# Attention scores with more than 64 contracted rows, probabilities as the stationary operand, no filler matmul in the step

### What does this kernel compute?

```python
B, T, C = x.shape                       # 4, 256, 256
q, k, v = split(h @ w_atten.T)          # h: layer norm of x, modulated; 16 heads of 16
q, k = rope(q), rope(k)
att = softmax(where(causal, q @ k.T / sqrt(16), -inf))
x = x + ga * ((att @ v) @ w_proj.T)
h = modulated_layernorm(x)
y = sum over the 2 best of 8 experts of prob * (silu(h @ w1) * (h @ w3)) @ w2   # hidden 176
y = y + (silu(h @ sw1) * (h @ sw3)) @ sw2                                       # hidden 352
x = x + gb * y
```

### What does the change do?

- Scores: heads of both parities lie from partition 0 in buffers of their own (`unit`); the contraction has 65 rows (queries first; rows 48 to 64 of the query operand are zero) or 67 rows (keys first, with the two rows of the maximum), where it had 62 and 64. The halves of the score blocks above the causal diagonal are no longer computed: the second keys-first matmul has 128 moving columns instead of 256, and so have both matmuls of the first query tile.
- Values: the probabilities are the stationary operand (128x128, float32) and V with its column of ones moves (17 columns), in three matmuls instead of two. The result has queries on the partitions, so it is divided straight from PSUM (`y_norm0`, `y_norm1`), and ScalarE's copies `y_out` and TensorE's transposes `y_turn` go; one `n_turn` a sequence replaces two.
- The matmul of ones at the head of each step (`WARM_STEP`) is left out.
- The constant rows of the score operands come by DMA from small tiles (4 transfers, 72 rows of 16 KB) instead of two memsets. The score buffers share an arena with expert weights, so 7 parts of the weights are split during attention and 5 parts of `w13` after it, before the 4 parts of `w2`.

```diff
-STACK = LEFT - 2
+STACK = 3 * D
+Q_ROWS = P // 2 + 1
+K_ROWS = Q_ROWS + 2
...
-WARM_STEP = 1
+WARM_STEP = 0
...
-    return -5 + 5 * n if n < EARLY_W else STEPS * B + 8 + 2 * (n - EARLY_W)
+    return -5 + 8 * n if n < EARLY_W else STEPS * B + 1 + 2 * (n - EARLY_W)
...
+            sp.wait_ge(S["pad_ready"], 3)
+            fixed_rows(0)
             for n in range(EARLY_CLEAR):
                 clear(sp, n)
+            fixed_rows(1)
...
-                        nc.scalar.copy(ysb[:, 2 * u:2 * u + 2, :], Y[:, :].rearrange("p (g q) -> p g q", g=2))\
-                          .then_inc(S["y_out"], 1)
...
+                    if name in ("y_norm0", "y_norm1"):
...
+                        link(VE.reciprocal(rden[:, :, :], YV[:, :, :, D]))
+                        VE.tensor_tensor(yn[:, :, u * P:(u + 1) * P].rearrange("p t (h d) -> p t h d", h=PAIRS),
+                                         YV[:, :, :, 0:D],
+                                         rden[:, :, :].unsqueeze(3).to_broadcast([P, TILES, PAIRS, D]), ALU.mult)\
+                          .then_inc(S["y_norm"], 1)
...
-                r = slice(64 * c, 64 * c + LEFT)
                 for j in range(2):
                     at = pair * T + j * P
-                    ko, qo = (b % 2) * PAIRS * T + at, (b % 2) * QSW + at
-                    last = M(ST[n % 2][:, j * T:(j + 1) * T], KS[r, ko:ko + P], QS[r, qo:qo + T], start=False,
-                             stop=(j == 1), skip_group_check=True)
+                    last = M(ST[n % 2][:, j * T:(j + 1) * T - j * P], unit(1, b, c)[0:K_ROWS, at:at + P],
+                             unit(0, b, c)[0:K_ROWS, at:(pair + 1) * T], start=False, stop=(j == 1), skip_group_check=True)
...
-                r = slice(64 * c, 64 * c + STACK)
                 for e in range(2):
                     at = (2 * pp + e) * T
-                    ko, qo = (b % 2) * PAIRS * T + at, (b % 2) * QSW + at + t * P
-                    last = M(bk[:, e, :], QS[r, qo:qo + P], KS[r, ko:ko + T], start=False, stop=(e == 1),
-                             skip_group_check=True)
+                    last = M(bk[:, e, 0:(t + 1) * P], unit(0, b, c)[0:Q_ROWS, at + t * P:at + (t + 1) * P],
+                             unit(1, b, c)[0:Q_ROWS, at:at + (t + 1) * P], start=False, stop=(e == 1), skip_group_check=True)
...
-                M(yq, V[:, b % VBUF, 0, o, :], PR[:, n % 3, 0:T], start=True, stop=False, skip_group_check=True,
-                  tile_position=(0, QUAD * quad))
-                M(yq[:, P:T], V[:, b % VBUF, 1, o, :], PR[:, n % 3, T:T + P], start=False, stop=True, skip_group_check=True,
-                  tile_position=(0, QUAD * quad)).then_inc(S["pv_done"], 1)
+                late, early = YV[:, 1, pair, :], YV[:, 0, pair, :]
+                M(late, PR[:, n % 3, P:T], V[:, b % VBUF, 0, o, :], start=True, stop=False, skip_group_check=True)
+                M(late, PR[:, n % 3, T:T + P], V[:, b % VBUF, 1, o, :], start=False, stop=True, skip_group_check=True)
+                M(early, PR[:, n % 3, 0:P], V[:, b % VBUF, 0, o, :], start=True, stop=True, skip_group_check=True)\
+                    .then_inc(S["pv_done"], 1)
```

More of the change, by code:

```diff
@@ L32 @@
 PAIRS = HEADS // 2
-LEFT = P // 2
-STACK = LEFT - 2
+STACK = 3 * D
+Q_ROWS = P // 2 + 1
+K_ROWS = Q_ROWS + 2
+UNIT = PAIRS * (2 * P)
 VW = D + 1
-QUAD = 32
 VBUF = 3
@@ L82 @@
 JOBS = STEPS * B + 4
-PARTS_W = [("w13", k, range(q, q + 2)) for k in range(KC) for q in range(0, WAYS, 2)] + \
+W13_COLS = KC * 2 * HIDDEN
+W13_EARLY = 5
+PARTS_W = [("w13", slot, None) for slot in range(W13_EARLY)] + \
           [("w2s", k, range(EXPERTS, WAYS)) for k in range(2)] + \
+          [("w13", slot, None) for slot in range(W13_EARLY, WAYS)] + \
           [("w2", k, range(q, q + 4)) for k in range(2) for q in range(0, EXPERTS, 4)]
-EARLY_W = sum(what != "w2" for what, _, _ in PARTS_W)
+EARLY_W = W13_EARLY + 2
 POOL_LAST = [0, 2, 5]
@@ L143, in turns @@
     return {piece: n for n, piece in enumerate(order)}
-T_TURN = turns("h_turn", "qk_turn0", "qk_turn1", "m_turn0", "m_turn1", "y_turn0", "y_turn1", "n_turn0", "n_turn1",
-               "h2_turn", "g_turn", "rank")
+T_TURN = turns("h_turn", "qk_turn0", "qk_turn1", "m_turn0", "m_turn1", "n_turn", "h2_turn", "g_turn", "rank")
 A_TURN = turns("qkv0", "qkv1", "proj0", "proj1")
@@ L195, in program @@
         gate_p = two("gate", [P, KC, EXPERTS])
-        w13_p = two("w13", [P, KC, WAYS * 2 * HIDDEN])
+        ARENA = W13_EARLY * W13_COLS + 4 * UNIT
+        arena_p = two("arena", [P, ARENA])
         w2s_p = two("w2s", [HALF, 2, SHARED * C])
@@ L216, in program @@
         PR = sb("PR", [P, 3, 3 * P])
+        mod4 = PR[0:B, :, :].rearrange("p n q -> p (n q)")[:, 0:4 * C]
         ysb = sb("ysb", [P, 4, T])
-        rden = sb("rden", [P, HEADS])
-        yn = sb("yn", [P, C])
-        y_p = two("y", [P, KC, P])
+        rden = sb("rden", [P, TILES, PAIRS])
+        yn = sb("yn", [P, TILES, C])
+        y_p = two("y", [P, KC, T])
         spread = sb("spread", [P, 3, C])
@@ L223, in program @@
         delta = sb("delta", [P, C])
+        negone = delta[0:K_ROWS - STACK, 0:T]
         rows = sb("rows", [P, NTILES, ROW])
@@ L262, in program @@
         hf = rb[:, :]
-        g8 = yn[0:EXPERTS, :]
+        g8 = ysb[0:EXPERTS, 0, :]
         padrow = gb_bc[:, :, :].rearrange("p b n -> p (b n)")[:, 0:ROW]
@@ L272, in h2, with unit @@
             return whole.rearrange("p (k q) -> p k q", k=KC)
-        w2_p = [KS[0:HALF, 0:2 * EXPERTS * C], QS[0:HALF, 0:2 * EXPERTS * C]]
-        w2_v = [w[:, :].rearrange("p (k n) -> p k n", k=2) for w in w2_p]
+        def unit(which, b, c):
+            lo = W13_EARLY * W13_COLS + (2 * (b % 2) + c) * UNIT
+            return arena_p[which][:, lo:lo + UNIT]
+        w2_at = WAYS * W13_COLS
+        w2_v = [w[0:HALF, w2_at:w2_at + 2 * EXPERTS * C].rearrange("p (k n) -> p k n", k=2) for w in arena_p]
         XR, XT, YR = 10, 3, 3
@@ L294, in program @@
         Y = bank("Y")
+        YV = Y[:, 0:TILES * PAIRS * VW].rearrange("p (t h w) -> p t h w", t=TILES, h=PAIRS)
         TB = bank("TB")
@@ L300, in program @@
         S = {n: sem(n) for n in """ld_const ld_c ld_wmod ld_wmod_late ld_ident ld_x0 ld_x ld_qkv ld_proj ld_gate ld_part0 ld_part1
-            pad_ready xs_clear consts_ready vones_ready ones_ready y_clear stack_const chain_v chain_p
+            pad_ready xs_clear consts_ready vones_ready ones_ready y_clear fixed_even fixed_odd chain_v chain_p
             c_exp c_silu mod_done mod_copied mod_ready modt_full modT_ready wqkv_hi wqkv_ready
@@ L304, in program @@
             h_ready rope_added qk_hi stack0_even stack0_odd stack1_even stack1_odd sq_full sq_free m_hi
-            m_even m_odd st_full p_exp pv_done y_out t_full t_free a_full a_free b_full b_free
+            m_even m_odd st_full p_exp pv_done y_norm t_full t_free a_full a_free b_full b_free
             ln2_var ln2_rstd ln2_xn mods_stored ld_gb spread_ready y_hi x1_ready rows_ready h2_hi
@@ L312, in program @@
         stack_sem = [[S["stack0_even"], S["stack0_odd"]], [S["stack1_even"], S["stack1_odd"]]]
+        fixed_sem = [S["fixed_even"], S["fixed_odd"]]
         class Chain:
@@ L336, in part_views @@
             what, k, ways = PARTS_W[n]
[L337 to L343, removed]
+            if what == "w13":
+                at = slice(k * W13_COLS, (k + 1) * W13_COLS)
+                return w13[:, at], wstage[:, n % 2, 0:W13_COLS], [w[:, at] for w in arena_p]
+            cols = len(ways) * C
+            lo = (ways[0] - (EXPERTS if what == "w2s" else 0)) * C
+            src = w2[:, k, ways[0] * C:ways[0] * C + cols]
+            home = {"w2s": w2s_p, "w2": w2_v}[what]
+            return src, wstage[0:HALF, n % 2, 0:cols], [w[:, k, lo:lo + cols] for w in home]
         def jobs_at(step, lag):
@@ L382, in _, with fixed_rows @@
             sp.dma_start(gate_f[:, :, :], gate.rearrange("(k p) n -> p k n", p=P)).then_inc(S["ld_gate"], 16)
-            sp.wait_ge(S["pad_ready"], 2)
+            def fixed_rows(parity):
+                lo = W13_EARLY * W13_COLS + 2 * parity * UNIT
+                for which, rows_, src in ((0, Q_ROWS, padrow[0:Q_ROWS - STACK, 0:T]), (1, K_ROWS, negone)):
+                    dst = arena_p[which][STACK:rows_, lo:lo + 2 * UNIT].bitcast(F32).rearrange("p (j t) -> p j t", t=T)
+                    sp.dma_start(dst, src.unsqueeze(1).to_broadcast([rows_ - STACK, 2 * PAIRS, T]))\
+                      .then_inc(fixed_sem[parity], 16)
+            sp.wait_ge(S["pad_ready"], 3)
+            fixed_rows(0)
             for n in range(EARLY_CLEAR):
                 clear(sp, n)
+            fixed_rows(1)
             def late_loads():
@@ L406, in stack @@
                 sp.wait_ge(S["t_free"], T_TURN["front", "qk_turn1", b] + 1)
-                if b == 0:
-                    sp.wait_ge(S["stack_const"], 2)
                 if b >= 2:
                     sp.wait_ge(S["st_full"], HEADS * (b - 2) + PAIRS * (c + 1))
```

(90 more changed lines are left out.)

13 lines of the change are left out of this document (2 added, 11 removed).

### Where does the old version spend its time?

How to read it: one execution, slowest core, us unless ns; L and a number is a source line. 1 busy time by engine, 2 the same in 40 slices (tenths; PEclk the granted TensorE clock), 3 DMA queues, 4 the chain that set the end, 5 groups by cost and what they waited for, 6 DMA issues and landing times.

```text
span 360.4 us, 5522 instructions
## 1 busy us (share of the span) xinstructions
PE 314.1 (87%) x1709; PEld 207.0 (57%) x1709; DVE 205.1 (57%) x565; ACT 115.0 (32%) x283; POOL 76.0 (21%) x89
## 2 busy tenths in 40 slices
PE   6488879999999989999999979994877999999910
PEld 3252445545655556655555544543866999999910
DVE  4865565424364545664556351244878687777437
ACT  1212021312233332343233231333273455555500
POOL 3521110100110101110401003010255124444453
PEclk9999895555899999999999995796998999999965
DMA  7994918914136930059303301020032322442064
GB/s 235 337 333 105 136 42 152 223 60 141 59 108 112 161 99 0 5 76 155 131 19 82 85 0 64 1 84 0 2 99 87 87 78 89 138 120 73 15 177 172
DMA packets 29973, 37.33 MB, mean 104 GB/s; under 512 B 4067, under 2 KB 24804, under 8 KB 29946
## 3 DMA queue, kind: packets, MB, share of 16 engines
q1 hardware_dynamic: 24234, 28.89, 34.6%
q0 software_dynamic: 1872, 4.23, 3.3%
q10 hardware_dynamic: 3840, 3.86, 3.3%
HBM read 16.60 MB, written 14.86 MB: 87 GB/s over the span
## 4 chain that ended last, share of the span: by engine, by line
PE 72%; DVE 15%; DMA 5%; issue 3%; SPq 2%; ACT 2%; POOL 1%; ACTq 0%; POOLq 0%; DVEq 0%
PE Y L1084 10%; PE ST L1029 10%; PE ST L1051 8%; PE SQ L1072 7%; PE A L1029 5%; PE Y L1029 5%; PE Y L1086 4%; PE ST L998 4%; PE SQ L1066 3%; PE TB L1029 2%; SPq L415 2%; PE ST L1045 2%; DVE xn L695 2%; PE SQ L1207 2%; DMA wstage<-in_wproj 2%
## 5 line engine op out<-in xcount | busy, mean ns | idle before, releaser
L836 DVE TENSOR_REDUCE rowmax<-SQ 128x2 f32<-128x256 f32 (+1 forms) x64 | 35.4, 556 | 59.9 <-PE SQ L1072 59.9
L573 ACT ACTIVATE PR<-ST 128x384 f32<-128x384 f32 x64 | 31.0, 491 | 78.6 <-PE ST L1051 78.6
L1084 PE MATMUL Y<-PR,V 128*17 128x256 f32 x128 | 42.1, 418 | 0.0
L1072 PE MATMUL SQ<-KS,QS 62*128 62x256 f32 x128 | 36.0, 366 | 0.0
L1051 PE MATMUL ST<-QS,KS 64*128 64x256 f32 x128 | 35.2, 358 | 0.0
L1051 PEld LDWEIGHTS ST<-QS,KS 64*128 64x128 f32 x128 | 21.1, 206 | 15.8 <-issue 15.8
L535 POOL DMA_INDIRECT ys<-V,target x23 | 22.3, 971 | 26.5 <-DVE target L981 22.6
L1072 PEld LDWEIGHTS SQ<-KS,QS 62*128 62x128 f32 x128 | 21.6, 211 | 9.6 <-issue 3.7
L494 POOL DMA_INDIRECT xs<-rows,slot x16 | 16.0, 1003 | 49.7 <-DVE slot L803 46.2
L1086 PE MATMUL Y<-PR,V 128*17 128x128 f32 x128 | 26.3, 293 | 0.0
L510 POOL TENSOR_TENSOR ra<-ra,rb 128x256 f32<-128x256 f32 x8 | 7.7, 963 | 85.6 <-DVE rb L881 85.6
(11 more groups left out here) (246 smaller groups left out, 700.7 us busy)
## 6 DMA issues: line engine op xcount, KB each, us to landing
wstage<-in_w SPq DMA_DIRECT2D x14, 352.0 KB
xs<-gb_bc SPq DMA_DIRECT2D x9, 520.0 KB, 9.1
xs<-gb_bc ACTq DMA_DIRECT2D x7, 520.0 KB, 3.2
QS<-qk_hi SPq DMA_DIRECT2D x16, 128.0 KB, 4.4
KS<-qk_hi SPq DMA_DIRECT2D x16, 128.0 KB, 4.9
spread<-mods SPq DMA_DIRECT2D x4, 384.0 KB, 5.8
PR<-xs SPq DMA_DIRECT2D x11, 130.0 KB, 2.1
wstage<-in_wmod SPq DMA_DIRECT2D x1, 1024.0 KB, 7.1
```

The lines of the kernel that those rows point to most:

```text
L573: nc.scalar.activation(PR[:, n % 3, :], ST[n % 2][:, 0:3 * P], ACT.Exp, scale=D ** -0.5)\
L836: VE.tensor_reduce(rowmax[:, t, col:col + 2], src, AX.X, ALU.max).then_inc(S["sq_free"], 1)
L1072: last = M(bk[:, e, :], QS[r, qo:qo + P], KS[r, ko:ko + T], start=False, stop=(e == 1), skip_group_check=True)
L1084: M(yq, V[:, b % VBUF, 0, o, :], PR[:, n % 3, 0:T], start=True, stop=False, skip_group_check=True, tile_position=(0, QUAD * quad))
```

### How long did it take before?

| | value |
|---|---|
| measured time, median of 3 | 359.38 us (353.03 to 361.88) |
| profiled execution, span | 360.4 us |
| busy PE / DVE / ACT / POOL | 314.1 / 205.1 / 115.0 / 76.0 us |
| chain that ended last | PE 72%, DVE 15%, DMA 5%, issue 3% |
| first and last values of attention in the chain | 68.9 and 240.2 us |
| granted TensorE clock, 40 slices of 9 us, in tenths | 9999895555899999999999995796998999999965 |
| DMA busy share, same slices | 7994918914136930059303301020032322442064 |

### What was expected?

TensorE was taken to bound attention. From 359 us, 67 came off (42 steps, most of 20 clock, 5 transposes) and 21 came back (16 waits, 4 to 5 constant rows and weight parts): 313 us, range 296 to 340.

### What happened to the run time?

Run time went up by 11.0%.

The changed kernel takes 392.63 us, median of 4 runs (392.34 to 397.44), against 359.31 us before (353.03 to 361.88): ratio 1.110, 95% interval 1.097 to 1.123. Runs of one kernel can fall into a faster and a slower group (before: one run at 353.03, three from 359.2 to 361.9), and the ratios in this document compare the faster groups, so this one is larger than the ratio of the two medians. The profiled executions have spans of 390.7 and 360.4 us.

What follows compares the result with a forecast made beforehand.

Steps and rivals of the forecast that it cites:

- The start: Kernel start and after attention: constant rows by DMA and five weight parts moved behind attention cost 4 to 5 us.
- The clock in attention: First sequence of attention: half clock costs some 20 us; full-height scores make most good if sparse array use lowers it.
- The rival: All of attention falls to 1.2 GHz without filler and long values matmuls: about 378 us; chance of slower 0.06.
- The step at half clock: Attention, in the slower case: a step takes about 2.9 us, 48 us more over 64 steps, less 24 already lost.
- A step: Attention, one keys-first pair to the next: falls from 2.15 to 1.4 to 1.6 us; 64 steps save about 42 us.
- The four scores and two masks: Within an attention step: scores and masks should need about 0.7 us, and the filler is gone.
- the values: Within an attention step: six records at an estimated 0.11 us at full clock, 0.66 us, perhaps 0.9 with worse overlap.
- The new waits on VectorE: Attention: VectorE nearly full at shorter steps, only two score banks between it and TensorE; 16 us for new waits.

### Why was the prediction wrong?

It said 313 us, 296 to 340; the kernel took 392.6. Two steps of it failed, and either was enough to leave the range: with the start mended and the clock still low the kernel took 346.3 us, and the 41 us that mending the start gave back, added to 313, make an estimate of 354.

**The start, sized at a few microseconds.** The prediction allowed 4 to 5 us for the constant rows of the score operands, now written by DMA, together with the moved weight parts. The start alone cost 50.7 us, and this is the main cause of the measured outcome: the profiled span grew by 30.3 us, and its first scores started 50.7 us later. (The other half of that term was small: from the last values to the end the kernel took 1.4 us longer.) The transfers have 17 and 19 rows. While they ran, windows show the DMA engines busy at a share of 0.07, moving 23 GB/s, and everything behind them in the queue waited. With each transfer cut into 16 rows and a rest, the same bytes in the same place, the kernel took 351.7 us, 41 less. With memsets in their place it took 346.3, 46 less. The term of 4 to 5 us had no rate behind it, and the row counts, which the diff shows (`Q_ROWS - STACK`, `K_ROWS - STACK`), were left out of account. That the row count is what matters is shown by the run with 16 rows: 23 GB/s at a share of 0.07 before it, 164 to 299 GB/s at 1.11 to 1.15 after it. What makes 17 and 19 rows slow is not shown.

**The clock in attention, which I expected to rise.** The prediction took the half clock of the first sequence for a sign of a sparsely used array and expected scores of full height to cure most of it, a gain of some 20 us. The mean clock of attention fell instead, from 0.88 to 0.62. What pulls it down is the new form of the values: with the scores changed and the values left as they were, the clock is 0.93 and the kernel takes 326.7 us, against 351.7 with the new values (both with the transfers cut at 16 rows and no filler); with the values changed alone, the old kernel without its filler (355.7 us, 349.2 by its quickest runs) takes 405.8 us, at a clock of 0.54. The cure by full-height scores came in part at most: with the new scores alone the first 11.8 us of attention still ran at 0.50, with TensorE busy for all of them. TensorE was busy all the while in the changed kernel too, 20.00 of 20 us at a clock of 0.50 from 200 to 220 us, so its busy share in the profile doesn't tell the clock.

**The rival had half of the mechanism.** As the way to a slower kernel the prediction named the clock falling over all of attention, because the filler (a matmul of ones in each step) and the long values matmuls are gone, at about 378 us. The clock did fall, and the filler has no part in it: put back, it left the clock at 0.61 (0.62 without) and cost 5 to 8 us; taken out of the old kernel, it left 0.90 (0.88 with) and gave back about 2%. The step at half clock was also over-priced, 2.9 us against 2.33 measured, and the rival's own terms (359 and 48 less 24) give 383, not 378, before any cost at the edges.

**What was right, and what was a little off.** A step (the scores of one head, the queries-first scores of one tile, the values of one head) was forecast at 1.4 to 1.6 us at full clock, from 2.15, and came out below that, at 1.24. The four scores and two masks take 0.65 us (forecast 0.7), the values 0.59 (forecast 0.66 to 0.9). The forecast for the values halved 0.22 us a record, taking it for half clock; the profile's clock column reads 1.00 at that place, but the halving is borne out: six records take 0.59 us at full clock and 1.17 at half. The gain on the scores does not come from the halved matmuls alone. In the kernel before, a mask and two queries-first scores of 256 columns took 0.64 us, from 151.51 to 152.15:

```profile
150.88 0.27 PE L1045 MATMUL ST<-ident_b,mask_b 128*128 128x256 bf16 x1
151.08 0.50 PE L1051 MATMUL ST<-QS,KS 64*128 64x256 f32 x2
151.51 0.28 PE L1066 MATMUL SQ<-mask_b,ident_b 128*128 128x256 bf16 x1
151.72 0.50 PE L1072 MATMUL SQ<-KS,QS 62*128 62x256 f32 x2
152.15 0.61 PE L1084 MATMUL Y<-PR,V 128*17 128x256 f32 x2
```

The same three matmuls with 65 rows in place of 62 take 0.46 us with the old values behind them and 0.36 with the new. Part of that lies between the mask on 128 rows and the scores behind it: their starts stand 0.21 us apart in the kernel before (151.51 and 151.72) and 0.04 in the changed one (132.85 and 132.89), and for the keys-first scores 0.20 (150.88 and 151.08) and 0.02 (132.56 and 132.58). No run isolates where the distance came from.

The new waits on VectorE, sized at 16 us, were all but absent: TensorE waited 2.9 us for the maxima, where in the kernel before it waited 1.8. That isn't owed to the low clock alone: with the scores changed alone and a clock of 0.93, it waited 2.6 us for them.

**How the terms add up.** From 392.6: cutting the transfers gives 41 us, undoing the values 25 more, and the kernel stands at 326.7, about 8% under the old one by the ratio of 0.921. That is 14 us above the time forecast for the whole change, but reached by the scores and the dropped filler alone.

**Still open.** The runs show that the values part as a whole lowers the clock. They don't separate the 17 moving columns from the three 128x128 weight loads a step, or from the transposes and copies that went with it. Weight loads were busy for 146.8 of the 160.3 us of attention in the changed kernel, 95.7 of 180.6 before, and 81.7 of 135.2 with the scores changed alone.

### What carries over to other kernels?

Look at the row count of a small transfer (here 17 and 19 rows were slow and 16 were not), and watch for a DMA share of 0.07 with the queue's issues taking 10 us and more: here four such transfers early in a queue held up everything behind them, the first scores by 50.7 us. A matmul form that is cheaper at full clock can be dearer in the kernel, so compare the granted clock of the stretch before and after, not only the distance of the starts; here 1.24 us a step at full clock lost to 1.52, as the mean clock was 0.62 and 0.93. Take a filler out and time it before believing that it holds the clock; here that gave back about 2%.

### What did the runs show of the hardware that I had not expected?

- Transfers of 17 and 19 rows of 16 KB in 1 KB runs moved at 22 to 23 GB/s, and issues that stood behind them took 11.7 to 13.5 us; cut into 16 rows and a rest, each pair was issued in 2.4 to 2.8 us. No run shows why.
- TensorE was busy 227.9 of 230.7 us with a mean granted clock of 0.54, when each step's values were six float32 records with 17 moving columns. With the 256- and 128-column form instead, and new scores, it was busy 125.2 of 135.2 us, which is less, at 0.93.
- A 128x256 bf16 filler matmul of ones in every step changed the clock by 0.02 or less, in both kernels.
- The values with a 128x128 float32 stationary take six records in 0.59 us at full clock and 1.17 at half, about 0.1 and 0.2 us each, although only 17 columns move.
- At the start, 16 records with the same stationary size and 4 moving columns took 3.55 us in the kernel before, 0.22 each, and 1.92 in the changed kernel, 0.12 each. The profile's clock column reads 1.00 in both places. In the kernel before, eight 128x512 bf16 matmuls of ones took 3.58 us at 1.85 us and 1.90 us at 33.33 us, the clock column again reading 1.00 both times; so for the first microseconds of a trace the durations tell more than that column.
